# The router's four logit groups in four PSUM banks instead of two

### Which function is being tuned?

```python
xn = layernorm(x)                                   # x: 8 x 4096 x 1024
xq, xk = rotary(xn @ wq.T), rotary(xn @ wk.T)
attn = softmax(xq @ xk.T / sqrt(1024))
a = (attn @ (xn @ wv.T)) @ wo.T
logits = xn @ router_w                              # 1024 -> 16 experts
probs = softmax(logits)
weights, indices = top_k(probs, 2)
weights = weights / (weights.sum() + 1e-9)
comb = sum(one_hot(indices, 16) * weights)
h = silu(xn @ wg_r[e]) * (xn @ wu_r[e]) * comb[e]   # 16 routed experts, all computed
f = shared_experts(xn) + sum_e h[e] @ wd_r[e]
out = x + a + f
```

### What does the change do?

Each of the four router groups of a query tile takes a PSUM bank of its own, banks 0 to 3, in place of banks 0 and 1 twice.

```diff
             for s4 in range(4):
                 q0 = s4 * 128
-                rb = s4 % 2
+                rb = s4
                 trt = self.mm_group(
                     rb, self.pb[rb][:, 0:NE],
                     [(xnt[:, c * 512 + q0:c * 512 + q0 + 128],
                       rws[:, c * NE:(c + 1) * NE]) for c in range(NCH)],
                     waits=bxt.rd() + [tok_wq])
```

### What does the profiler show before the change?

The page is one execution under the profiler, slowest core; times in us unless marked ns, Lnnn a source line. Parts: engine busy times, 40 slices in busy tenths (PEclk is TensorE's granted clock), DMA queues, the critical chain, the costliest instruction groups (busy, mean ns, idle before and its releaser), DMA issues.

```text
span 4354.6 us, 49439 instructions; the slowest of 8 cores (4287.6 to 4354.6 us)
## 1 busy us (share of the span) xinstructions
PE 3555.2 (82%) x15904; PEld 1533.6 (35%) x15904; DVE 1466.5 (34%) x3681; ACT 605.2 (14%) x1507; POOL 23.6 (1%) x50
## 2 busy tenths in 40 slices
PE   3555453888888888888787859999999999999999
PEld 1111221333333333333333324444444444444443
DVE  4555100434343434333434323232323232323231
ACT  2222110111111111111111101010101010101010
POOL 0000000000000000000000000000000000000000
PEclk8777786988888988787898779999999999999999
DMA  5444899101010101010101054343434353434342
GB/s 121 136 132 127 154 138 136 46 18 42 18 42 18 42 18 42 6 54 6 54 6 44 5 130 165 120 170 116 174 116 173 108 169 117 167 121 165 112 161 101
DMA packets 110218, 412.58 MB, mean 95 GB/s; under 512 B 13312, under 2 KB 21760, under 8 KB 87312
## 3 DMA queue, kind: packets, MB, share of 16 engines
q1 hardware_dynamic: 105520, 359.06, 25.2%
q0 software_dynamic: 3296, 41.98, 7.2%
q10 hardware_dynamic: 1152, 8.39, 0.5%
HBM read 415.57 MB, written 58.85 MB: 109 GB/s over the span
## 4 chain that ended last, share of the span: by engine, by line
PE 70%; DMA 13%; DVE 7%; issue 6%; ACT 3%; DVEq 0%; SPq 0%; ACTq 0%; POOL 0%; POOLq 0%
PE pb L101 70%; DMA wdr_bf<-wdr 6%; DMA f_wd<-wdr_bf 2%; ACT d_P L101 2%; DMA f_wgu<-wgu_bf 1%; DMA d_stl<-stab 1%; DVE b_st L101 1%; DVE d_OT L101 1%; DVE b_kswp L101 1%; DMA b_x<-x 1%; DVE d_qfm L101 1%; DVE d_O L101 1%; DMA f_wus<-wus 1%; DVE b_xntok L101 1%; ACT d_qraw L101 1%
## 5 line engine op out<-in xcount | busy, mean ns | idle before, releaser
L101 PE MATMUL pb<-f_xnt,f_wgu 128*128 128x512 bf16 x4096 | 908.8, 380 | 33.1 <-DMA f_xnt<-xn_sp 20.0
L101 PE MATMUL pb<-Vs,d_PT 128*128 128x512 bf16 x2048 | 578.1, 422 | 91.9 <-DVE d_PT L101 91.9
L101 PEld LDWEIGHTS pb<-f_xnt,f_wgu 128*128 128x128 bf16 x4096 | 392.2, 98 | 519.8 <-issue 65.6
L101 PE MATMUL pb<-Kfm,d_qfm 128*128 128x512 bf16 x2048 | 484.8, 401 | 11.7 <-ACT d_cbt L101 11.7
L101 PE MATMUL pb<-f_wd,f_h 128*128 128x512 bf16 x2048 | 460.8, 383 | 28.3 <-DMA f_wd<-wdr_bf 14.1
L101 DVE CAST d_PT<-pb 128x128 bf16<-128x128 f32 x1024 | 288.4, 290 | 257.8 <-PE pb L101 256.6
L101 DVE SCALAR_TENSOR_TENSOR f_uu<-pb,f_cb 128x512 bf16<-128x512 f32 x256 | 177.0, 691 | 572.0 <-PE pb L101 572.0
L101 ACT ACTIVATE f_sg<-pb 128x512 bf16<-128x512 f32 x256 | 152.8, 597 | 1319.4 <-PE pb L101 1226.1
L101 PEld LDWEIGHTS pb<-Kfm,d_qfm 128*128 128x128 bf16 x2048 | 207.3, 102 | 278.9 <-issue 108.2
L101 PEld LDWEIGHTS pb<-f_wd,f_h 128*128 128x128 bf16 x2048 | 195.1, 98 | 294.1 <-issue 82.1
L101 PEld LDWEIGHTS pb<-Vs,d_PT 128*128 128x128 bf16 x2048 | 177.3, 106 | 252.4 <-issue 170.0
(11 more groups left out here) (89 smaller groups left out, 2217.9 us busy)
## 6 DMA issues: line engine op xcount, KB each, us to landing
f_wgu<-wgu_bf SPq DMA_DIRECT2D x126, 1024.0 KB, 5.0
f_wd<-wdr_bf SPq DMA_DIRECT2D x128, 512.0 KB, 3.3
b_x<-x SPq DMA_DIRECT2D x32, 512.0 KB, 5.3
b_ct<-ctab SPq DMA_DIRECT2D x64, 256.0 KB, 3.0
b_stl<-stab SPq DMA_DIRECT2D x64, 256.0 KB, 3.4
wgu_bf<-wgu POOLq DMA_DIRECT2D x16, 1024.0 KB, 31.3
d_ct<-ctab SPq DMA_DIRECT2D x64, 256.0 KB, 3.3
d_stl<-stab SPq DMA_DIRECT2D x64, 256.0 KB, 3.5
```

The lines of the kernel that those rows point to most:

```text
L101: inst = getattr(eng, meth)(*args, **kw)
```

### How fast was the old version?

| | us |
|---|---|
| time, median of 3 runs | 4347.82 |
| the three runs | 4315.56, 4347.82, 4764.98 |
| the profiled execution's own time | 4356.25 |
| span of its slowest core (core 6) | 4354.6 |
| spans of all 8 cores | 4287.6 to 4354.6 |
| TensorE busy, whole span | 3555.2 |
| TensorE busy in the attention phase (753 to 2543 us) | 1474.4 of 1790 |
| VectorE busy in the attention phase | 704.1 of 1790 |
| mean granted TensorE clock in the attention phase | 0.85 |

### What happened to the run time?

Faster: a run takes 1.3% less time than it did.

| | before | after |
|---|---|---|
| median of 26 runs each, us | 4374.21 | 4312.87 |
| lowest of them, us | 4315.56 | 4263.73 |
| ratio, with its 95% interval | | 0.9873 [0.9838, 0.9908] |
| span of core 4, profiled execution, us | 4307.1 | 4252.5 |
| spans of all 8 cores, us | 4287.6 to 4354.6 | 4240.9 to 4266.9 |

The kernel became 1.3% faster, 0.9 to 1.6% by the interval; within the bound of 2% that counts as no change, but it is clear of noise. In many executions of every kernel, those of the experiments too, one die or both ran at a lower granted clock; these count in the medians and are left out of the ratios.

A forecast was written before the change was run, and what follows sets the result against it. The prediction took TensorE to bound the stage, standing still for banks not yet freed. Removing the wait gave a floor of 33 us, the clock a ceiling of 46; 40 taken off 4332 gave 4292 us, 4262 to 4340 eight times in ten.

The forecast's parts named there:

- The wait at the third group: Router, third group of each query tile: its wait for the first group's logit copy goes at seven tile boundaries, 33 us.
- The clock term: First 16 projection matmuls after the router: without the stop the clock may hold; 6.06 us before, 1.89 us for eight at 1.00.
- The ceiling of 6.5 us a boundary: Tile boundary: VectorE's first copy of a swapped tile cannot come before about 971.9, was 978.42; at most 46 us in all.
- The 40 us taken as likely: Whole kernel: gain taken between the floor of 33 us and the ceiling of 46 us.
- Bank 2, which the third projection needs after the third router group: Third projection after the router: needs bank 2 at about 971.1 and finds it free some tenths of a us later.
- Denser work costing clock: TensorE, whole kernel: denser work is granted less clock; 33 us won and 67 lost would give about 4366 us.
- the base of 4332 us: Kernel before: average of the two lower of its three times, from which the gain of 40 us was taken off.

### Why was the prediction right, and where its sum was short?

**The main cause.** The third router group of each tile shared a bank with the first. It could not start until VectorE had copied the first group's logits out, and VectorE came to that copy only behind the routing chain of the tile before. TensorE stood still 4.7 us at each of seven tile boundaries and then ran at a low clock (0.52 at one of them). With a bank per group the waits for the logit copy fell from 33.5 to 6.5 us and the ratio was 0.9873 [0.9838, 0.9908]. Put back alone, with all four banks kept, that wait brought the ratio to the kernel before to 1.001 [0.9999, 1.002]. With the copies moved to ScalarE and the banks left as they were, the wait of the third group fell from 4.74 to 0.54 us and the ratio was 0.9921 [0.9896, 0.9947]. The cause is VectorE's order of work; the shared bank is only where it reached TensorE.

The Trainium skill, "Perfetto Trace Analysis", section "Matmuls", says that independent matmul groups should rotate through different PSUM banks, so that the evacuation of one overlaps the next group's matmuls. The trace agrees, with 33.5 us of such waits before and 6.5 after; the run with the copies on ScalarE adds that an evacuation that is prompt makes two banks nearly enough.

**The wait at the third group, forecast at 7 x 4.7 = 33 us.** It went, at every boundary, as forecast: all 32 router matmuls of a tile now run in one piece.

**The clock term, forecast as possible, up to 1.8 us a boundary.** It is real. At the boundary that was worked out, the first 16 projection matmuls took 6.06 us at a granted clock of 0.52 before and 3.61 us at 1.00 after. That boundary was one of the slower ones: on core 0 six of seven took 4.81 to 4.97 us. Its price for eight matmuls at full clock, 1.89 us, is borne out by the third projection of the changed kernel. The run that only filled the stop with unread matmuls shows that the idle stop is what lowers the clock there: the projection took 3.61 us again, and the kernel was 0.33% faster though the third group started as late as before. By the Trainium skill, "TensorE: Matmul & The Clock Gate", Part 1, the throttled clock is the default state and activity releases it; these rows agree, with 0.52 behind the stop and 1.00 where the stop was filled or gone.

**The ceiling of 6.5 us a boundary, 46 us in all.** The prediction held that a boundary cannot gain more than 6.5 us, as VectorE must end its routing chain and the four logit copies before it can copy the first swapped tile of the projections. This is the step that was short. For what it counted it was near: counted from the router's start, that first copy came 6.7 us earlier on the core for which it was worked out, and the first score matmul came 6.0 us earlier on average over the cores. But the sum ended there, and took the rest of the tile as unchanged. From the first score matmul to the next router, with the same work, a tile took 187.34 us before and 186.08 us after on average; the filled stop alone brought it to 186.72. Together that is 7.3 us a tile, 51 us over seven tiles in place of at most 46. The 40 us taken as likely are 0.9% of 4332 us; measured were 1.3%, or 40 to 70 us by the interval.

**Bank 2, which the third projection needs after the third router group, forecast as free some tenths of a us after it is wanted.** The third projection waits 0.85 us at the boundary shown and 1.2 us at most, 6.5 us in all, more than some tenths. It lies off the path: VectorE goes from the four logit copies to the first cast without a gap, and where the copies were on ScalarE and this wait was gone, a boundary with a fast projection was no shorter (24.57 us to the first score matmul, 24.52 with the change).

**Denser work costing clock, the way to a slower time.** The prediction feared that TensorE, working more densely, would be granted less clock, and read a sign of it in two cores of the kernel before (0.889 against 0.903, 67 us apart). It did not come: the granted clock of the cores was 0.907 to 0.913 after, against 0.889 to 0.903 before. Nor was the sign one of density. The two cores do the same work; from its fourth to its sixth tile boundary core 6 took 235.5 and 235.4 us a tile, where cores 0 to 5 took 215 to 219 us, with a granted clock of 0.78 to 0.80 against 0.90 on core 2. That is more than 30 of the 67 us. Why the clock fell there stays open.

**The time.** 4292 us was forecast with a range of 4262 to 4340, and the median was 4312.87. The gain was larger than forecast and yet the median lies 21 us higher: the base of 4332 us was taken from the two lower of three times, and over 26 runs the kernel before has a median of 4374.21. So the base was 42 us too low and the drop, 61 us between the medians, 21 us larger than forecast. Both medians depend on how many of the 26 times were long ones (up to 4834 us before and 4801 us after), and that the two deviations partly cancel is luck. Between the lowest times the drop is 51.8 us.

### What carries over to other kernels?

When TensorE waits for a tiny copy, look at what stands before that copy in the reading engine's list: the wait is as long as that queue, and a free bank or an idle engine removes it. Count with each stop of TensorE also the slower matmuls behind it, and follow them past the next stage: here the stop cost 5.1 us a tile and its clock about 2.2 us more. A partial version can show nothing: with three banks in place of four the waits stayed at 33.2 us.

### What was not expected of the hardware?

- Twenty matmuls that do no useful work made the kernel faster, ratio 0.9967 [0.9951, 0.9983].
- The loss of clock does not end with the first fast matmul: in the stretch that begins with the first score matmul, some 25 us behind the stop, a tile of the kernel before was still 187.34 - 186.08 = 1.3 us slower on average, though single tiles of either kernel lie anywhere from 184 to 191 us.
- Short stops can be enough. With the copies on ScalarE TensorE had idled 0.60 and 0.54 us around the first two router groups, and the next 16 matmuls took 5.30 us at one boundary and 3.61 us at another. What tells the two kinds apart is the output projection just before: at all 31 slow boundaries its 16 matmuls had taken 6.1 us or more (6.15 us at a boundary with a granted clock of 0.62 around them), at all 25 fast ones less than 6.0 us (4.94 us, clock 0.76). That alone does not do it: with four banks, where only the stop of 0.60 us is left, the projection was fast at all 56 boundaries, and at more than half of them the output projection had taken 6.1 us too. Which of the two is the cause, no run separates.
